# Powers multiplied in the natural layout and then turned, cross products on GpSimd, weights turned between chunks

**Profile.** The page is one execution under the profiler, slowest core; times in us unless marked ns, Lnnn a source line. Parts: engine busy times, 40 slices in busy tenths (PEclk is TensorE's granted clock), DMA queues, the critical chain, the costliest instruction groups (busy, mean ns, idle before and its releaser), DMA issues.

```text
span 628.7 us, 12375 instructions
## 1 busy us (share of the span) xinstructions
PE 552.2 (88%) x4597; PEld 439.6 (70%) x4597; DVE 419.0 (67%) x931; ACT 265.7 (42%) x593; POOL 210.3 (33%) x298
## 2 busy tenths in 40 slices
PE   4926996489889999999999999999999999985997
PEld 4826973367666787778677768776788687764776
DVE  6897721347659874986598669756965886585642
ACT  2724555123543553455245514552643354214320
POOL 3199602014514522352225222423251342044000
PEclk9957999799879999999999999999999999977999
DMA  8901331010010001000100010000000000000000
GB/s 251 261 1 36 74 66 17 0 18 1 1 18 2 1 2 34 1 2 2 37 2 1 10 26 1 2 1 17 2 1 1 19 1 1 18 1 1 1 18 17
DMA packets 29916, 15.12 MB, mean 24 GB/s; under 512 B 18536, under 2 KB 28448, under 8 KB 29856
## 3 DMA queue, kind: packets, MB, share of 16 engines
q1 hardware_dynamic: 29856, 14.30, 9.0%
HBM read 10.11 MB, written 4.19 MB: 23 GB/s over the span
## 4 chain that ended last, share of the span: by engine, by line
PE 53%; DVE 24%; ACT 8%; POOL 7%; issue 6%; DMA 1%; SPq 0%; DVEq 0%; ACTq 0%; POOLq 0%
PE bank L1524 16%; PE bank L1532 12%; PE bank L1706 5%; PE bank L1516 3%; DVE arena L1268 3%; PE bank L1739 3%; PE bank L1490 3%; ACT arena L887 2%; DVE arena L1295 2%; DVE arena L1287 2%; POOL arena L655 2%; PE bank L1430 2%; POOL arena L725 2%; PE bank L1690 1%; PE bank L1425 1%
## 5 line engine op out<-in xcount | busy, mean ns | idle before, releaser
L1524 PE MATMUL bank<-arena,weightsT 128*128 128x256 f32 x640 | 151.9, 390 | 3.0 <-DVE arena L1225 2.3
L1532 PE MATMUL bank<-weightsT,arena 128*128 128x256 f32 x576 | 135.8, 386 | 7.4 <-DVE arena L1311 4.9
L1524 PEld LDWEIGHTS bank<-arena,weightsT 128*128 128x128 f32 x640 | 120.8, 193 | 27.5 <-issue 7.5
L1532 PEld LDWEIGHTS bank<-weightsT,arena 128*128 128x128 f32 x576 | 109.0, 192 | 27.1 <-issue 8.8
L725 POOL TENSOR_TENSOR arena<-arena,xT 128x512 f32<-128x512 f32 x40 | 46.6, 1190 | 106.9 <-DVE arena L1268 106.9
L1329 DVE COPY_PREDICATED arena<-above,bank 128x256 f32<-128x256 int32 x128 | 46.1, 437 | 33.9 <-ACT arena L1000 33.9
L1000 ACT ACTIVATE arena<-bank 128x256 f32<-128x256 f32 x128 | 38.8, 389 | 35.0 <-PE bank L1706 35.0
L684 POOL TENSOR_SCALAR shift<-meanvar 128x2 f32<-128x2 f32 x24 | 4.6, 192 | 145.9 <-DVE meanvar L1172 145.9
L1490 PE MATMUL bank<-arena 128*64 128x32 f32 x1024 | 35.2, 236 | 19.7 <-POOL arena L655 18.9
L783 ACT ACTIVATE arena<-bank 128x512 f32<-128x512 f32 x56 | 33.5, 600 | 41.1 <-PE bank L1516 15.0
L1516 PE MATMUL bank<-ident,arena 128*128 128x128 f32 x224 | 35.9, 287 | 15.9 <-ACT arena L887 9.1
(11 more groups left out here) (198 smaller groups left out, 942.4 us busy)
## 6 DMA issues: line engine op xcount, KB each, us to landing
generated_tokens<-out_sb SPq DMA_DIRECT2D x16, 128.0 KB, 2.7
tokens_in<-generated_tokens SPq DMA_DIRECT2D x16, 128.0 KB, 2.9
out<-out_sb SPq DMA_DIRECT2D x8, 256.0 KB, 2.1
arena<-in_x SPq DMA_DIRECT2D x2, 512.0 KB, 4.9
arena<-in_L_attn_qkv_w SPq DMA_DIRECT2D x1, 768.0 KB, 7.4
arena<-in_L_ffn_w_gate SPq DMA_DIRECT2D x1, 768.0 KB, 10.3
arena<-in_L_ffn_w_up SPq DMA_DIRECT2D x1, 768.0 KB, 11.9
arena<-in_L_ffn_w_down SPq DMA_DIRECT2D x1, 768.0 KB, 11.6
```

Source lines behind the costliest of these rows:

```text
L1524: last = mm(bank2(b)[:, ft, :], w(name, kt, c0 + ft * P, P), x[:, kt, :], start=(kt == 0), stop=(kt == FT - 1))
L1532: last = mm(bank2(b)[:, tt, :], x(kt, tt), w(name, kt, 0, D), start=(kt == 0), stop=(kt == kts - 1))
```

**Timings so far.**

- time, median of 3 runs: 631.74 us (631.1 to 636.15)
- profiled execution: time, span: 630.47 us, 628.7 us
- busy: PE 552.2, DVE 419.0, ACT 265.7, POOL 210.3 us
- preamble, until ScalarE starts the first normalisation: about 97 us of the span

**Reference program.**

```python
# token generation: H = 256 channels (tokens), N = 64 modes, L = 256 positions, C has 8 blocks
dt = jnp.exp(log_dt)
A = -jnp.exp(inv_A_real) + 1j * A_imag
dtA = A * dt[:, None]
dA = (1.0 + dtA / 2) / (1.0 - dtA / 2)
C_term = C * B[None]
V = jnp.exp(jnp.log(dA)[:, :, None] * jnp.arange(L))     # the powers dA^l, l = 0..255
K = 2.0 * jnp.einsum('chn,hnl->chl', C_term, V).real
# h = K; then layer 0 (attention, FFN) and layer 1 (mixing with linear attention, gated FFN) on h
```

**Change tried.**

- Powers 3, 5, 6 and 7 of the high table are multiplied by GpSimd in the loaded layout (`zh`), all 256 tokens at once, and TensorE turns all seven; before, powers 1, 2, 4 and the factors were turned and GpSimd multiplied in the turned layout, in two halves of the tokens.
- GpSimd makes all eight cross products, and the real product of chunk 2, which VectorE made before.
- The order in which tables, C and weights are turned: `start` and the low tables come after w4, and w5 and w6 come among the tables. Groups w7 to w10 are turned behind chunk 1, w11 and w12 behind chunk 3, w13 and w14 behind chunk 5, all through one PSUM bank; w15 to w20 stay behind the last chunk.
- VectorE's parity operations and GpSimd's clearing of xT come later; ScalarE copies the first two high tables before it fills the first columns.

```diff
@@ -168,22 +168,27 @@
 
 
 EARLY_W = 5
-PRE = ["c0", "c1", "c2", "c3", "low0", "w0", "start", "w1", "low1", "w2", "low2", "w3", "low3", "w4", "high5", "c4",
-       "high6", "z6", "c5", "high7", "z7", "c6", "c7"]
-CHUNK_NAMES = [f"chunk{i}" for i in range(CHUNKS)]
-POST = ["vec"] + [f"w{k}" for k in range(EARLY_W, W_GROUPS)]
-TABLES = ["low0", "start", "low1", "low2", "low3", "high5", "high6", "high7"]
-
-
-TURN, E_BANKS, OUT, E2_BANK, TA_BANK, POST_TURN = (4, 5, 6), (4, 5), (0, 1), 6, 7, (2, 3)
+PRE = ["c0", "c1", "c2", "w0", "w1", "w2", "w3", "w4", "start", "low0", "low1", "low2", "low3", "e1", "e2", "e4",
+       "c3", "e3", "c4", "c5", "c6", "c7", "w5", "w6", "e5", "e6", "e7"]
+AMONG = {1: (7, 8, 9, 10), 3: (11, 12), 5: (13, 14)}
+CHUNK_NAMES = [name for i in range(CHUNKS) for name in [f"chunk{i}"] + [f"w{k}" for k in AMONG.get(i, ())]]
+POST = ["vec"] + [f"w{k}" for k in range(15, W_GROUPS)]
+TABLES = ["low0", "start", "low1", "low2", "low3", "e1", "e2", "e4"]
+POOL_PB = 2
+DVE_PB = [i for i in range(CHUNKS) if i != POOL_PB]
+
+
+TURN, E_BANKS, OUT, LATE_BANK, TA_BANK, POST_TURN = (4, 5, 6), (4, 5), (0, 1), 6, 7, (2, 3)
 PRE_AT, USED_E = {}, None
 _used, _turn, _post = [0] * NB, 0, 0
 for _name in PRE + CHUNK_NAMES + POST:
     if _name.startswith("low"):
         _b = int(_name[3:])
-    elif _name in CHUNK_NAMES:
+    elif _name.startswith("chunk"):
         USED_E = USED_E or list(_used)
         _b = OUT[int(_name[5:]) % 2]
+    elif _name in CHUNK_NAMES:
+        _b = LATE_BANK
     elif _name in POST:
         _b = POST_TURN[_post % 2]
         _post += 1
...
@@ -451,22 +457,22 @@
             nat[name] = carve(0, (o // P) * i)
 
         c_nat = carve(1, B * TT * NS * 2).rearrange("p (b t n c) -> p b t n c", b=B, t=TT, c=2)
-        zn = carve(1, 8 * 2 * TT * NS).rearrange("p (k c t n) -> p k c t n", k=8, c=2, t=TT)
+        zn = carve(1, 5 * 2 * TT * NS).rearrange("p (k c t n) -> p k c t n", k=5, c=2, t=TT)
+        pool_t = carve(1, 3 * 2 * TT * NS)
         gap = carve(1, 4096)
         half_t = [gap[:, i * P:(i + 1) * P].rearrange("p (t n) -> p t n", t=TT) for i in range(8)]
+        zh = gap[:, 1536:1536 + (HI - 1) * 2 * TT * NS].rearrange("p (a c t n) -> p a c t n", a=HI - 1, c=2, t=TT)
         q01 = gap[:, 1024:1536].rearrange("p (l t) -> p l t", l=2)
         cbT = carve(1, 2 * B * T).rearrange("p (c b t) -> p c b t", c=2, b=B)
         e_flat = carve(1, 2 * T * HI)
         e1, e2 = (e_flat[:, i * T * HI:(i + 1) * T * HI].rearrange("p (t a) -> p t a", t=T) for i in range(2))
 
-        scratch = sb("scratch", [P, 2560])[:, :]
+        scratch = sb("scratch", [P, 2048])[:, :]
         pn = scratch[:, 0:LOW * 128].rearrange("p (k t n) -> p k t n", k=LOW, t=TT)
         b_nat = scratch[:, 512:768].rearrange("p (t n c) -> p t n c", t=TT, c=2)
         bz = scratch[:, 768:1024].rearrange("p (t c n) -> p t c n", t=TT, c=2)
         tb = scratch[:, 1024:2048]
-        e_bank = [banks[b][:, 0:TC * HI].rearrange("p (t a) -> p t a", t=TC) for b in E_BANKS + (E2_BANK,)]
-        z_high = {6: [scratch[:, c * 256:(c + 1) * 256] for c in range(2)], 7: [k_in[c][:, 1, :] for c in range(2)]}
-        pool_t = [scratch[:, 512:896], scratch[:, 2048:2432]]
+        e_bank = [banks[b][:, 0:TC * HI].rearrange("p (t a) -> p t a", t=TC) for b in E_BANKS]
         signs = sb("signs", [P, 2])
 
         def product_buffer(i):
...
@@ -624,28 +630,25 @@
             link(pl.memset(head_sel[:, :, :, :], 0.0))
             link(pl.memset(head_sel[:, 0, 0, :], 1.0))
             link(pl.memset(head_sel[:, 1, 1, :], 1.0))
-            for u in range(STREAMS):
-                link(pl.memset(xT[u][:, :, :], 0.0))
             pl.memset(neg_half[:, :], -0.5).then_inc(consts_made, 1)
 
-            def high_powers(h):
-
-                for k in (6, 7):
-                    a = 1 << (k - 5)
-                    ts = slice(h * HALF_T, (h + 1) * HALF_T)
-                    zr, zi = (z_high[k][c][:, ts].unsqueeze(2).to_broadcast([P, HALF_T, a - 1]) for c in range(2))
-                    x1, x2 = e1[:, ts, 1:a], e2[:, ts, 1:a]
-                    t1, t2 = (x[:, 0:HALF_T * (a - 1)].rearrange("p (t a) -> p t a", t=HALF_T) for x in pool_t)
-                    pl.tensor_tensor(t1, x1, zr, ALU.mult)
-                    link(pl.tensor_tensor(t2, x2, zi, ALU.mult))
-                    link(pl.tensor_tensor(e1[:, ts, a + 1:2 * a], t1, t2, ALU.add))
-                    pl.tensor_tensor(t1, x2, zr, ALU.mult)
-                    link(pl.tensor_tensor(t2, x1, zi, ALU.mult))
-                    last = pl.tensor_tensor(e2[:, ts, a + 1:2 * a], t1, t2, ALU.subtract)
-                    if k == 6:
-                        link(last)
-                last.then_inc(e_made, 1)
-                pool.wait_ge(e_made, h + 1)
+            def high_powers(a, n):
+
+                x, y = zh[:, 0:n], zh[:, a:a + n]
+                zr, zi = zh[:, a - 1, 0], zh[:, a - 1, 1]
+                t = pool_t[:, 0:n * 2 * TT * NS].rearrange("p (c a m) -> p c a m", c=2, a=n)
+                def whole(v):
+                    return v.rearrange("p a c t n -> p a c (t n)")
+                def part(v, c):
+                    return v[:, :, c].rearrange("p a t n -> p a (t n)")
+                def over(v):
+                    return v.rearrange("p t n -> p (t n)").unsqueeze(1).to_broadcast([P, n, TT * NS])
+                pl.tensor_tensor(whole(y), whole(x), zr.rearrange("p t n -> p (t n)").unsqueeze(1).unsqueeze(1)
+                                 .to_broadcast([P, n, 2, TT * NS]), ALU.mult)
+                pl.tensor_tensor(t[:, 0], part(x, 1), over(zi), ALU.mult)
+                link(pl.tensor_tensor(t[:, 1], part(x, 0), over(zi), ALU.mult))
+                pl.tensor_tensor(part(y, 0), part(y, 0), t[:, 0], ALU.subtract)
+                pl.tensor_tensor(part(y, 1), part(y, 1), t[:, 1], ALU.add).then_inc(e_made, 1)
 
             def cross_product(i):
                 if i >= 2:
...
@@ -658,18 +661,31 @@
                                  e2[:, ts, 1:HI].unsqueeze(2).to_broadcast([P, TC, B, HI - 1]), ALU.mult)\
                   .then_inc(cross_made, 1)
 
-            pool.wait_ge(high_copied, 5)
-            high_powers(0)
+            def real_product(i):
+                b, v = pre(i - 2)
+                pool.wait_ge(full[b], v)
+                ts = slice(i * TC, (i + 1) * TC)
+                pl.tensor_tensor(pb[i % 2][:, :, :, 1:HI],
+                                 cbT[:, 0, :, ts].rearrange("p b t -> p t b").unsqueeze(3)
+                                 .to_broadcast([P, TC, B, HI - 1]),
+                                 e1[:, ts, 1:HI].unsqueeze(2).to_broadcast([P, TC, B, HI - 1]), ALU.mult)\
+                  .then_inc(pool_pb_made, 1)
+
+            pool.wait_ge(tables_made, len(TABLES))
+            high_powers(2, 1)
+            pool.wait_ge(e_made, 1)
+            high_powers(4, 3)
+            for u in range(STREAMS):
+                last = pl.memset(xT[u][:, :, :], 0.0)
+            last.then_inc(edges_made, 1)
+            for b in TURN:
+                pool.wait_ge(emptied[b], USED_E[b])
             for c in range(2):
                 pl.memset(cross[c][:, :, :, 0:1], 0.0)
-            for name in ("c5", "c6", "c7"):
-                b, v = pre(name)
-                pool.wait_ge(emptied[b], v)
-            cross_product(0)
-            cross_product(1)
-            high_powers(1)
-            for i in range(2, CHUNKS - 1):
+            for i in range(CHUNKS):
                 cross_product(i)
+                if i == POOL_PB:
+                    real_product(i)
             pool.wait_ge(weights_in[0], 16)
 
 
...
@@ -793,23 +809,11 @@
                 act.wait_ge(emptied[b], v)
                 ac.activation(qt[:, :, 0:2], q01.rearrange("p l t -> p t l"), ACT.Copy).then_inc(q_started, 1)
 
-            def high_table(k):
-                b, v = pre(f"high{k}")
+            def high_table(a):
+                b, v = pre(f"e{a}")
                 act.wait_ge(full[b], v)
-                a = 1 << (k - 5)
                 ac.activation(e1[:, :, a], bank2(b)[:, 0, :], ACT.Copy)
                 ac.activation(e2[:, :, a], bank2(b)[:, 1, :], ACT.Copy, scale=signs[:, 0:1]).then_inc(emptied[b], 1)
-                act.wait_ge(emptied[b], v)
-                act.sem_inc(high_copied, 1)
-
-            def high_factors(k):
-                b, v = pre(f"z{k}")
-                act.wait_ge(full[b], v)
-                for c in range(2):
-                    last = ac.activation(z_high[k][c], bank2(b)[:, c, :], ACT.Copy)
-                last.then_inc(emptied[b], 1)
-                act.wait_ge(emptied[b], v)
-                act.sem_inc(high_copied, 1)
 
             def weight_group(k):
                 copy_out(wt[:, k * 512:(k + 1) * 512], *pre(f"w{k}"))
...
@@ -820,14 +824,11 @@
                     copy_out(cbT.rearrange("p c b t -> p (c b t)")[:, k * 512:(k + 1) * 512], *pre(name))
                 elif name == "start":
```

(96 more changed lines are left out.)

**Effect.** Run time went up by 3.0%.

| | before | after |
|---|---|---|
| median | 633.75 us (631.1 to 636.15, 4 runs) | 652.97 us (649.44 to 654.56, 4 runs) |
| profiled execution: time, span | 630.47 us, 628.7 us | 654.24 us, 652.5 us |
| mean granted clock of TensorE in it | 0.954 | 0.914 |

The ratio is 1.0297, 95% interval 1.0226 to 1.0367: the change made the kernel 3% slower. All four executions after show a mean clock of 0.911 to 0.921.

The account below looks back on a forecast made before the run. The preamble bounds: token generation must end before block 0 is normalised. Chunks end at 39 + 30 + 4 + 12.6 = 85.6 us; +0.7 - 1.6 + 1 = 0.1 us. Forecast 631.3 us, range 626.5 to 635.5.

Parts of the forecast that it names:

- The forecast of the schedule: Preamble: VectorE begins low powers near 21.4 us, first chunk near 39, GpSimd has chunk 2's products by about 53 us.
- The stops were forecast as 6, 3.3 and 3.3 us: Behind chunks 1, 3 and 5, late weights sharing one bank wait for ScalarE; together 12.6 us.
- The groups taken from behind the last chunk: Before the first normalisation: ten weight groups moved away save only 1.6 us, since it waits for the stored tokens.
- The sum: Whole kernel: +0.7 - 1.6 + 1 = 0.1 us against before.
- 3 us of cold clock for the first: First chunk: 3 us extra for TensorE's cold clock, on top of 3.75 us a chunk.
- the way to a slower time: Whole kernel: slower by over 1% was given chance 0.05; the prediction describes only a faster way, about 625 us.
- The last term: Start of the main part: TensorE idles some 6 us before it, after which the clock is low; costs 1 us.
- GpSimd's larger share and the high powers multiplied in the loaded layout: Rival without groups between chunks: TensorE still waits, chunks take 6.8 us, end near 94 us, about 642 us; no chance given.
- The stops alone: Rival without groups between chunks: only 12 us of stops go, chunks stay 6.85 us, 642 us; no chance given.

**Why the prediction was wrong.**

**Main cause.** The change made the kernel slower, 652.97 against 633.75 us, because the weight groups turned between the chunks leave TensorE short of work while it waits for ScalarE's copies: four short transposes, then an idle stop, three times behind chunk 1 and once each behind chunks 3 and 5. Its granted clock fell from 1.00 to 0.50 (2.4 to 1.2 GHz) near the end of the first of these stops (1.98 us idle), at about 52.2 us, and did not come back in the chunks that follow. The chunk products are busy 52.0 us instead of 35.2 us. With the same stops filled by 44 useless transposes the clock stays at 1.00 from chunk 1 through the last chunk and the changed kernel takes 629.31 us; with the groups moved behind the last chunk it takes 625.57 us, and with one group behind each of six chunks, so that no copy of a group is waited for, 626.11 us.

**What was right.** The forecast of the schedule held. VectorE began the low powers at 21.1 us (forecast 21.4), the first chunk started at 39.3 us (39), GpSimd had the products of chunk 2 ready at 53.3 us (53). The stops were forecast as 6, 3.3 and 3.3 us; with the clock held up by filling transposes TensorE spent 5.9, 3.4 and 3.4 us between the chunks, and the last chunk ended at 84.2 us against a forecast of 85.6 us. The groups taken from behind the last chunk gave back 1.5 us (1.6), because the first normalisation waits for the stored tokens and no longer for ScalarE's copies. The sum, 0.1 us more than before, is that of a kernel whose clock stays up, and such a kernel, the one with the stops filled, was measured at 629.31 us, 0.65% below the one before and inside the range of 626.5 to 635.5 us, though some 4 us under what the sum says. (The forecast of 631.3 us is not quite that sum either: it lies 0.4 us below the median of before, not 0.1 us above.)

**The step that failed.** The prediction gave each of the eight chunks 3.75 us, added 3 us of cold clock for the first, "about 1 us" for chunk 2 and none for chunks 3 to 7. It gave no reason for this; it took for granted that the clock rises again under chunk products, as it had done in the kernel before some 4 us into chunk 2. The runs show 0.50 through all of chunks 2 to 7: 41.6 us for six chunks (three pairs of 13.87 us) in place of 6 x 3.75 + 1 = 23.5 us, 18 us more. The stops at that clock were 14.8 us instead of 12.6 us. The range had no room for this, and the way to a slower time was not weighed: only a 5% chance was given. The last term, 1 us for a cold start of the main part, was too small as well, but it did no lasting harm: the start cost 2.5 us, which were made up before the end. The 4.4 us by which the last 77 us of the profiled execution took longer than before came at a lower clock (0.87 against 0.94). The same stretch takes 77 us with no group between the chunks and with one behind each of six chunks, so it is not what makes the changed kernel slow; why the clock is lower there, and whether the rest of the change has a share in it, stays open.

**The rivals.** GpSimd's larger share and the high powers multiplied in the loaded layout were not the cause: with only the weight groups moved away all of this stays, and the kernel is 1.3% faster than before. The stops alone were not either: filled with other work they still hold up the chunks for 12.7 us, and the time is 629.31 us, 3.7 us more than without any group there.

**How sure the fall is.** It varies from execution to execution. With the stops filled behind chunk 1 only, six executions of ten took 643 to 646 us and four 634 to 637 us. In the kernel before, the four groups behind chunk 1 alone left the usual time unchanged (632.79 us), but three executions of ten took 648 to 651 us at a mean clock of 0.92; that they lost it in the chunks is likely but not shown, for none of the three was traced. The changed kernel showed the loss in all four of its executions, by their mean clock of 0.911 to 0.921; one of them was traced. What decides, in one execution, whether the clock comes back under chunk products stays open; it was not tried whether denser work just ahead of a chunk brings it back every time.

The Trainium skill (TensorE: Matmul & The Clock Gate, "What's actually happening") says that the low clock is the resting state and that sustained activity releases it. By that rule the clock would have risen in chunk 2 as it did in the first chunk, which agrees with it: that one started at 0.50 and was at 1.00 after 6 us, less than the 6.9 us of chunk 2. Chunks 2 to 7 do not: three stretches of 13.87 us without a gap, and one of 27.52 us in the kernel before with groups turned behind chunks 1 and 3, stayed at 0.50. The measurement decides.

**What to carry to other kernels.**

Before putting small pieces of TensorE work into a gap, ask whether TensorE will wait for their results inside the gap: a chain of short transposes through one PSUM bank is a row of stops, and the clock that falls there can cost more than the stops (filling the stops gave back 23.7 us here, taking groups and stops away altogether only 3.7 us more). Spread such pieces so that none waits (one behind each chunk, 626.11 us), or leave them where TensorE has much other work (625.57 us); more banks between the chunks were not tried. And read the granted clock by stretches of a few microseconds, with the times of single executions beside their mean clock: a loss that comes and goes with the clock does not show in the order of the instructions.

**What the hardware did that I had not expected.**

- Gapless work need not bring the clock back. The small chunk products (128x64 weights, 32 columns) ran 13.87 us on end at 0.50 three times in the changed kernel, and 27.52 us once in the kernel before with groups behind chunks 1 and 3, in executions where the same products had brought the clock from 0.50 to 1.00 within 6.5 us at the first chunk. Their rate was not what differed: at 0.50 the changed kernel issued 43 and 44 of them in 2 us in the first chunk, just ahead of the rise, and 42 to 44 in 2 us inside chunks 2 to 7.
- Plain transposes did it where the chunk products did not: behind the last chunk of the changed kernel the clock rose at about 110 us, some 4 us after the 128x128 weight groups began at 106 us. In the two other traces whose last chunk ended at 0.50 it rose 4.8 and 5.1 us after these groups began.
- The length of an idle stretch alone does not tell whether the clock falls. With one group behind each chunk TensorE idled 2.55 us at once and stayed at 1.00; with the stops filled behind chunk 1 only, it fell in an idle stretch of 2.04 us.
- Useless work can pay: 44 added transposes took 23.7 us from the changed kernel.
